# A four-layer graph network on one core: the last layer's products spread over the sixteen stripes of the next graph's first layer

**Profile.** How to read it: one execution, slowest core, us unless ns; L and a number is a source line. 1 busy time by engine, 2 the same in 40 slices (tenths; PEclk the granted TensorE clock), 3 DMA queues, 4 the chain that set the end, 5 groups by cost and what they waited for, 6 DMA issues and landing times.

```text
span 2680.1 us, 42816 instructions
## 1 busy us (share of the span) xinstructions
PE 2184.2 (81%) x12528; PEld 1044.1 (39%) x12612; DVE 1305.3 (49%) x2669; ACT 953.0 (36%) x1964; POOL 603.7 (23%) x596
## 2 busy tenths in 40 slices
PE   4789887998779977898878978799877998789820
PEld 2345343543345343443434534354333534345310
DVE  6931278113962149512692127811396215941259
ACT  5821257102751047410582126610275104831101
POOL 2510034100530015200351004310053002420045
PEclk9989999999989999999998999999998998999965
DMA  8900778026850459306690077702685055920531
GB/s 221 313 36 16 276 225 260 1 112 222 269 175 16 187 165 303 107 16 236 191 304 32 16 283 229 249 1 114 221 270 173 16 206 171 308 77 16 212 134 63
DMA packets 372601, 431.60 MB, mean 161 GB/s; under 512 B 21106, under 2 KB 284276, under 8 KB 355956
## 3 DMA queue, kind: packets, MB, share of 16 engines
q1 hardware_dynamic: 369760, 420.33, 47.7%
q10 hardware_dynamic: 2708, 9.44, 1.1%
HBM read 417.11 MB, written 12.58 MB: 160 GB/s over the span
## 4 chain that ended last, share of the span: by engine, by line
PE 57%; DMA 17%; DVE 9%; issue 8%; ACT 5%; POOL 2%; SPq 1%; ACTq 0%; DVEq 0%; POOLq 0%
PE acc L462 13%; DMA col_ring<-adj 10%; PE acc L424 8%; PE acc L425 8%; PE acc L426 8%; DMA pair<-adj 7%; PE side L362 4%; PE acc L479 4%; PE acc L373 4%; ACT gate L624 2%; PE side L414 2%; DVE pair L816 1%; PE side L394 1%; DVE at L817 1%; PE side L380 1%
## 5 line engine op out<-in xcount | busy, mean ns | idle before, releaser
L362 PE MATMUL side<-ident,col_ring 128*128 128x128 f32 x2048 | 343.9, 292 | 219.9 <-DVE at L817 106.6
L1194 POOL TENSOR_TENSOR pair<-pair,gate 128x512 f32<-128x512 f32 x256 | 325.5, 1272 | 869.6 <-DVE pair L816 841.7
L462 PE MATMUL acc<-at,xs 128*64 128x512 f16 x3072 | 386.4, 410 | 79.3 <-DVE xs L910 65.2
L362 PEld LDWEIGHTS side<-ident,col_ring 128*128 128x128 f32 x2048 | 223.5, 145 | 507.1 <-DMA col_ring<-adj 254.9
L816 DVE TENSOR_TENSOR pair<-row_ring,side 128x512 f32<-128x512 f32 x512 | 350.1, 684 | 98.0 <-issue 57.0
L424 PE MATMUL acc<-at,pair 128*128 128x512 f16 (+1 forms) x1024 | 388.3, 379 | 0.0
L425 PE MATMUL acc<-at,pair 128*128 128x512 f16 (+1 forms) x1024 | 388.1, 379 | 0.0
L426 PE MATMUL acc<-at,pair 128*128 128x512 f16 (+1 forms) x1024 | 388.1, 379 | 0.0
L621 ACT ACTIVATE at<-side 128x512 f32 (+1 forms) x512 | 305.5, 597 | 219.5 <-PE side L362 208.7
L817 DVE TENSOR_TENSOR at<-side,at 128x512 f32 (+1 forms) x512 | 349.5, 683 | 0.0
L373 PE MATMUL acc<-pair,v 128*64 128x512 f32 x1024 | 286.6, 648 | 24.8 <-POOL v L1207 23.6
(11 more groups left out here) (143 smaller groups left out, 1889.2 us busy)
## 6 DMA issues: line engine op xcount, KB each, us to landing
col_ring<-adj SPq DMA_DIRECT2D x512, 256.0 KB, 4.8
row_ring<-adj SPq DMA_DIRECT2D x512, 256.0 KB, 4.7
pair<-adj SPq DMA_DIRECT2D x64, 1024.0 KB, 7.8
row_ring<-adj SPq DMA_DIRECT2D x32, 1024.0 KB, 6.6
col_ring<-adj SPq DMA_DIRECT2D x32, 1024.0 KB, 7.3
x<-x_in SPq DMA_DIRECT2D x8, 512.0 KB, 5.2
x_all<-x ACTq DMA_DIRECT2D x8, 512.0 KB, 3.5
y_all<-y ACTq DMA_DIRECT2D x8, 512.0 KB, 3.9
```

Source lines behind the costliest of these rows:

```text
L362: mm = nc.tensor.transpose(turn[:, q % 2, t * P:(t + 1) * P], col_ring[:, q, t, :], ident[:, :])
L462: mm = nc.tensor.matmul(acc[g * C:(g + 1) * C, home, :], xs[:, i, part_ * C:(part_ + 1) * C], at[:, h, i, c:c + W], start=(first and n == ...
L1194: nc.gpsimd.tensor_tensor(k, k, gate[:, 0, :], ALU.mult).then_inc(k_done[q], 1)
```

**Old kernel.**

| | value |
|---|---|
| time, median of 3 runs (lowest to highest) | 2685.4 us (2676.93 to 2688.44) |
| the profiled execution | 2681.96 us |
| its span | 2680.1 us |
| TensorE matmul busy | 2184.2 us (81%) |
| VectorE busy | 1305.3 us (49%) |
| ScalarE busy | 953.0 us (36%) |
| GpSimd busy | 603.7 us (23%) |
| mean granted TensorE clock | 0.936 of full |
| HBM read | 417.11 MB |

**Computes.**

```python
# layer 0
Ws = 0.5 * (W + swapaxes(W, -1, -2)); A = sigmoid(U @ U.T)
K = Ws * A[None]; deg = maximum(K.sum(-1), 1e-12); d = rsqrt(deg)
K = K * d[:, :, None] * d[:, None, :]
y0 = w_scale * einsum('bnm,bmc->bnc', K, x)
# layer 1: three times  h = relu(adj @ (h @ W + b)), then (h @ Wout + bout) * mask
# layer 2
y2 = einsum('bmn,bmo->bno', adj, x @ weight) + bias
# layer 3
y = matmul(adj, x) + x
y = matmul(y, weight) + bias
y = y / maximum(norm(y, axis=2), 1e-12)
mean, var = masked statistics of y over all graphs and nodes
y3 = relu(((y - mean) / sqrt(var + 1e-5) * gamma + beta) * mask)
```

**Change tried.** TensorE's work of layer 3 of graph b - 1 is now woven with all 16 stripes of layer 0 of graph b, written out instead of in a hardware loop. `at_product` is cut into its two halves of six matmuls; stripe i carries the two halves for stripe i + 2, after its units 1 and 2. The addition of x follows stripes 1 and 2. The evacuation of layer 3's sums by ScalarE is in the last pair of stripes, and the projection follows layer 0's own projection. The bias, the norm and its scaling of y follow layer 0's normalization, on VectorE, ScalarE and GpSimd. The first graph keeps its loop for layer 0, and the last graph has layer 3 alone.

```diff
+            def layers_3_and_0(b):
+
+                pe.wait_ge(e_sum, b * 2 * EPI - 1)
+                unit(b, 0, 0)
+                pe.wait_ge(x_lo, b * 4 - 1 + OPEN)
+                for q in range(KP):
+                    at_product(0, q)
+                pe.wait_ge(e_sum, b * 2 * EPI)
+                unit(b, 0, 1)
+                for q in range(KP):
+                    at_product(1, q)
+                for i in range(T):
+                    n, s = b * T + i, i % 2
+                    for q in range(Q):
+                        if i > 0 or q > 1:
+                            unit(b, i, q)
+                        if q == 0 and i > 1:
+                            k_pair(n - 2, s, 1, first=(i == 2))
+                        elif q in (1, 2) and i + 2 < T:
+                            at_product(i + 2, q - 1)
+                        elif q == Q - 1 and i > 0:
+                            k_pair(n - 1, 1 - s, 0, first=(i == 1))
+                    if i == 1:
+                        pe.wait_ge(x_lo, b * 4 + OPEN)
+                    if i in (1, 2):
+                        add_x(i - 1)
...
                 project_halves(0, b, fold)
+                if with_y:
+                    project_halves(3, b - 1, l3ws)
...
             with pe.Fori(1, B) as b:
-                layer_3(b - 1, True)
-                layers_0_to_2(b)
-            layer_3(B - 1, False)
+                layers_3_and_0(b)
+                layers_0_to_2(b, True)
+            layer_3(B - 1)
...
# ScalarE
                     head(b, i, 2)
+                    if with_y:
+                        evacuate(b - 1, 3, s)
                     k_sum(b * T + i, s, 0)
...
                 for h in range(2):
                     norm_steps(b, 0, h)
+                if with_stats:
+                    y_norm(b - 1)
...
# VectorE
                 norm(b, 0)
+                if with_stats:
+                    y_norm(b - 1)
                 for c in range(Q):
                     message(b, 1, c)
...
# GpSimd
                 residual(b, 1)
                 if with_stats:
+                    y_norm(b - 1)
                     stats(b - 1)
```

More of the change, by code:

```diff
@@ L151, in build @@
         proj = sem("proj")
+        y_proj = sem("y_proj")
         hid_mm = sem("hid_mm")
@@ L244, in build @@
         xs32 = xs[:, :, :].rearrange("p t c -> p (t c)").bitcast(F32)
-        PRODS = 1 + KP
+        PRODS = KP
         def evacs(b, e, n):
@@ L395, in project_halves @@
                                                   start=True, stop=True)
-                    mm.then_inc(proj, 1)
+                    mm.then_inc(y_proj if e == 3 else proj, 1)
             def hidden(b, n):
@@ L483, in row_product, with at_product @@
                 mm.then_inc(l2_used, 1)
[L485 to L489, removed]
+            def at_product(i, q):
+                mm = x_pair(i, q, KP + q, first=(i == 0), last=(i == T - 1))
+                if q == KP - 1:
+                    mm.then_inc(at_used, 1)
+                elif i == T - 1:
+                    mm.then_inc(prod, 1)
             def add_x(q):
@@ L496, in add_x @@
                             t = (q + g * KP) * TQ + n
[L497 to L502, removed]
-                pe.wait_ge(x_lo, b * 4 + 3 + OPEN)
[L505 to L516, removed]
+                            nc.tensor.matmul(acc[g * C:(g + 1) * C, KP + q, n * P:(n + 1) * P],
+                                             xs[:, t, part_ * C:(part_ + 1) * C], ident16[:, :], start=False, stop=False)
@@ L517, in layer_3 @@
+            def layer_3(b):
+                pe.wait_ge(x_lo, b * 4 + 3 + OPEN)
+                for i in range(HALF):
+                    for q in range(KP):
+                        at_product(i, q)
+                pe.wait_ge(x_lo, b * 4 + 4 + OPEN)
                 for q in range(KP):
                     add_x(q)
-                if more:
-                    for q in range(2):
-                        unit(b + 1, 2, q)
+                for q in range(KP):
+                    for i in range(HALF, T):
+                        at_product(i, q)
@@ L522, in layer_3 @@
                 project_halves(3, b, l3ws)
-                if more:
-                    two_stripes(b + 1, 1, first=True)
+            def layers_3_and_0(b):
+                pe.wait_ge(e_sum, b * 2 * EPI - 1)
+                unit(b, 0, 0)
+                pe.wait_ge(x_lo, b * 4 - 1 + OPEN)
+                for q in range(KP):
+                    at_product(0, q)
+                pe.wait_ge(e_sum, b * 2 * EPI)
+                unit(b, 0, 1)
+                for q in range(KP):
+                    at_product(1, q)
[14 more added lines that the diff above has]
+                        add_x(i - 1)
@@ L538, in two_stripes, with layer_0, layers_0_to_2 @@
                             k_pair(n + s - 1, 1 - s, 0)
-            def layers_0_to_2(b):
-                n = b * T
+            def layer_0(b):
+                for k in range(2 * Q + 2):
+                    unit(b, k // Q, k % Q)
+                two_stripes(b, 1, first=True)
                 with pe.Fori(2, TP) as jj:
                     two_stripes(b, jj)
+            def layers_0_to_2(b, with_y=False):
+                n = b * T
                 k_pair(n + T - 2, 0, 1)
@@ L563, in layers_0_to_2 @@
                 x_pairs(1, HALF + 4, T)
-                if type(b) is not int:
+                if with_y:
                     pe.wait_ge(y_bias, b * 2 + OPEN)
@@ L594, in _ @@
             pe.wait_ge(const_made, 1)
-            for k in range(2 * Q + 2):
-                unit(0, k // Q, k % Q)
-            two_stripes(0, 1, first=True)
+            layer_0(0)
             pe.wait_ge(b0_in, 32)
@@ L630, in k_sum, with pair_of_stripes @@
                 nc.scalar.activation(k, k, ACT.Copy, accum_out=part[:, s, q:q + 1]).then_inc(k_summed, 1)
-            def pair_of_stripes(b, jj, last):
+            def pair_of_stripes(b, jj, last, with_y=False):
                 for s in range(2):
@@ L677, in evacuate @@
                         act.wait_ge(l2_used, (b + 1) * T + OPEN_L2)
+                elif c == 0:
+                    act.wait_ge(prod, (b + 1) * PRODS)
                 else:
-                    act.wait_ge(prod, b * PRODS + 1 + c + 1)
+                    act.wait_ge(at_used, (b + 2) * T)
                 to, home = (HT3, KP + c) if e == 3 else (0, c)
@@ L700, in stats, with y_norm, y_store @@
                 nc.scalar.activation(sq, sq, ACT.Square).then_inc(y_diff2, 1)
-            def layers_0_to_2(b, with_stats=False):
-                with act.Fori(2, TP - 1) as jj:
-                    pair_of_stripes(b, jj, False)
-                pair_of_stripes(b, TP - 1, True)
+            def y_norm(b):
+                for h in range(2):
+                    act.wait_ge(y_bias, b * 2 + h + 1 + OPEN)
+                    nc.scalar.activation(half(tmp, h), half(y, h), ACT.Square).then_inc(y_sq, 1)
+            def y_store(b):
+                act.wait_ge(y_done, b * 2 + 2)
+                act.dma_start(y_all[bass.ds(b, 1), :, :].rearrange("a p n -> p (a n)"), y[:, :]).then_inc(y_out, 16)
+            def layers_0_to_2(b, with_stats=False):
+                if with_stats:
+                    nc.scalar.activation(warm[:, :], ones[:, 0:1], ACT.Sigmoid)
+                    head(b, 0, 0)
+                    with act.Fori(0, TP - 1) as jj:
+                        pair_of_stripes(b, jj, False)
+                else:
+                    with act.Fori(2, TP - 1) as jj:
+                        pair_of_stripes(b, jj, False)
+                pair_of_stripes(b, TP - 1, True, with_y=with_stats)
                 nc.scalar.activation(warm[:, :], ones[:, 0:1], ACT.Sqrt)
@@ L720, in layers_0_to_2 @@
                 if with_stats:
+                    y_store(b - 1)
                     stats(b - 1)
@@ L739, in layers_0_to_2, with layer_3 @@
                 act.dma_start(x3_all[bass.ds(b, 1), :, :].rearrange("a p n -> p (a n)"), x[:, :]).then_inc(x3_out, 16)
[L741 to L745, removed]
+            def layer_3(b):
                 for c in range(KP):
                     evacuate(b, 3, c)
[L748 to L756, removed]
+                y_norm(b)
+                y_store(b)
             start_at_one(act, *gated)
@@ L848, in mean_x @@
                 nc.vector.tensor_scalar(mean[:, :], mean[:, :], -1.0 / C, None, ALU.mult).then_inc(cent_mean, 1)
-                dve.wait_ge(cent_mean, b + 1)
             def norm(b, e):
@@ L857, in scaled @@
                 def scaled(h):
-                    dve.wait_ge(proj, b * 8 + 2 * e + h + 1)
+                    dve.wait_ge(proj, b * 2 * EPI + 2 * e + h + 1)
                     if e == 0:
@@ L985, in layers_0_to_2 @@
             def layers_0_to_2(b, with_stats=False):
-                with dve.Fori(2, TP) as jj:
+                for s in range(2):
+                    stripe(b, 0, s, first=True, start=(s == 0))
+                mean_x(b)
+                with dve.Fori(1, TP) as jj:
```

(20 more changed lines are left out.)

**After the run.** New time over old: 0.949, so faster.

The changed kernel takes 2545.65 us (median of 4 runs, 2543.91 to 2551.97) against 2681.16 us (4 runs, 2674.34 to 2688.44): a ratio of 0.949, with a 95% interval of 0.947 to 0.952. That is 135.5 us less, or 19.4 us for each of the seven graphs whose first layer now carries the products. The forecast was 2590 us and at least 2555 us.

What follows compares the result with a forecast made beforehand. TensorE and layer 3's tail bound stripes 0 to 3, transfers the rest. Fourteen stripes at 7.5 us, two at 6.9 and 0.9 for x give 119.7 instead of 132.9 us; about 13.5 us a graph, some 95 over seven: 2590 us, range 2555 to 2645.

Steps and rivals of the forecast that it cites:

- which limits act, and the direction: Layer 0: TensorE, then layer 3's tail hold the first four stripes, transfers the next twelve; 0.88 chance of over 0.5% faster.
- TensorE's load: Layer 0 stripes: a 1.42 us product raises TensorE's work from 5.1 to 5.4 us to 6.5 to 6.8 us a stripe.
- the term for stalls: Layer 0's fourteen stripes with a product: 7.5 us each, against the transfers' 6.9 us, as three nearly full engines hand over.
- The forecast's 119.7 us: Layer 0 stretch from 644.1 to 777.0 us: fourteen stripes, last two and addition of x together, instead of 132.9 us.
- the addition: Addition of x within layer 0's stripes: 0.9 us a graph.
- The last two: Layer 0's last two stripes, without a product: 6.9 us each.
- the 6.9 us a stripe: Transfer-bound loop of layer 0 before the change: twelve stripes until 777.0 us, 6.9 us each.
- The work on y: After the change, layer 3's work on y has the following products to hide behind.
- Layer 3's projection: 3.6 us at clock 0.50, falling into the wait for layer 0's normalization before 787.4 us.
- The rival of the forecast: Layer 0: delayed transposes or written-out code make stripes 8.5 us or more; at 8.6 us near 2700 us; slower: 0.07.

**Why the prediction was wrong.**

**The main cause of the gain, 135.5 us.** Layer 3's products used to stand in front, in stripes 0 and 1 of the next graph's layer 0, where TensorE was nearly full and the DMA engines were busy 0.54 of the time. Spread over sixteen stripes, they run in time that TensorE had free while transfers and VectorE set the pace. That this is the larger share is shown by the changed kernel with the products alone put back in front, which took 2633.1 us, 87.5 us more. That the spread products are hidden but for little is shown by leaving two thirds of their matmuls out, which gave 2547.0 us instead of 2545.7. The other 50.0 us, from 2683.1 to 2633.1, come with the rest of the change, above all the evacuation, projection and work on y moved behind layer 0: stripes 2 and 3, between which they stood, fell from 21.1 to 13.5 us by it. (The two parts add up to 137.5 us, as the kernel before had a median of 2683.1 us beside these runs and of 2681.2 beside the first.)

**Right: which limits act, and the direction.** The forecast said that stripes 0 to 3 were held by TensorE and the tail of layer 3, and stripes 4 to 15 by the transfers with VectorE close behind. The windows after agree: DMA share 1.01 and 0.99 from stripe 2 to 13, VectorE waiting for 3.5 of 69.1 us. In the changed kernel TensorE has joined them: 48 of the 70 stripes 4 to 13 of seven graphs take its own 6.76 or 6.77 us, and the others are longer, among them one of 8.05 us in which the chain of waits goes to a late transfer; the mean is 6.90. The Trainium skill, "DMA: Bandwidth & Descriptors", Specifications, gives a limit of about 358 GB/s from HBM for one core; an estimate from that page would be 2.1 MB in 5.9 us a stripe. This case's traces stay below that: they reach 301 to 313 GB/s at a DMA share of 1.0, and the measurement decides, 6.7 to 7.0 us for 2.1 MB.

**Right: TensorE's load.** 6.5 to 6.8 us a stripe was forecast; without other holds it is 6.77 us (counted back from the two kernels in which the products had a third more and twice the matmuls) or 6.75 (from the chain of waits of the changed kernel).

**Wrong: the term for stalls.** The step that failed is "7.5 us for each of fourteen stripes with a product", 0.6 us above the transfers' pace, because three nearly full engines hand over through two halves of one buffer. The ten stripes 4 to 13 went from 6.82 to 6.90 us, so 0.08 us instead of 0.6. TensorE at 96% of its time hardly slowed the others: VectorE waited for only 3.5 of 69.1 us, so the transposes came nearly always in time. Work between units does delay something, but little: with a whole product, 1.42 us, in one gap the shortest stripe took 6.90 instead of 6.76 us and the kernel 2558.8 us, some 13 us more. With 6.9 in place of 7.5 the sum is 8.4 us a graph smaller, 111.3 instead of 119.7, and its gain 21.6 us a graph; measured were 19.4. The time would have been 2534 us, inside 0.5% of the measured 2545.7. The range's lower end, 2555 us, left no room for stalls that don't come.

**Errors that cancelled.** The forecast's 119.7 us reach from a point 20.5 us after the end of layer 2 (644.1 us in the kernel before) to the last `k_pair` of layer 0. Over this stretch the changed kernel takes 111.2 us in the mean of seven graphs. That agrees with the 111.3 us without stalls, but partly by luck. Stripes 4 to 13 took 69.0 us and not 75.0, and stripes 2 and 3 with the addition of x 14.3 and not 15.9: these are the stalls that didn't come, and the addition. Stripes 0 and 1 were put at 15.0 us although three of stripe 0's four units had been transposed at 644.1 us; 8.5 us of them remained, 6.5 less. The last two were put at 13.8 us, but take 19.3 us until the last `k_pair`, 5.5 more, in both kernels alike. Also, the graph that was read took 132.9 us over this stretch, where the mean of seven before is 130.6, so the gain is 19.4 us and not 21.6. And the 6.9 us a stripe came from a window that begins 5.4 us after stripe 4 (688.5 us) and ends some 5 us behind stripe 15; the two cancel, and the ten stripes 4 to 13 of that graph do take 6.9.

**Small terms.** The work on y after layer 0's normalization was forecast to hide behind the products that follow, those of layer 1; it does. The time from the first product to the first aggregation is 26.4 us, 26.8 before. A timeline of VectorE in the changed kernel shows its last piece done at 758.4 us and 9.38 us of idle time before the messages (the bracket is the idle time before the instruction and what ended it):

```profile
757.73 0.69 DVE L1065 TENSOR_TENSOR y<-y,rstd 128x512 f32<-128x512 f32 x1 [0.92 <-POOL rstd L1277]
767.80 0.69 DVE L969 TENSOR_TENSOR rows<-side,bias 128x512 f32<-128x512 f32 x1 [9.38 <-PE side L415]
```

Layer 3's projection was to fall into the wait for layer 0's normalization. It mostly does: from the last `k_pair` to layer 1 the mean went from 8.5 to 9.2 us, 0.7 us a graph that the forecast put at nothing. In two of the seven graphs the granted clock is 0.50, the 1.2 GHz level, in all of that stretch; there the two projections are longer than the wait, and it takes 11.39 us, with TensorE busy throughout (a window of the changed kernel):

```profile
1032.33:1043.72 11.39, 11.39 (x64) 11.27 (x65) 5.87 (x15) 2.69 (x5) 0.00 (x0) 0.50 0.08 33
```

The first unit of stripe 0, whose transposes the change brought 4.4 us earlier, was no part of the gain: with it put back behind the first product the kernel took 2543.5 us.

**The rival of the forecast**, stripes of 8.5 us or more from delayed transposes or from the written-out code, didn't come: even with every matmul of the products issued twice a stripe took 8.06 us, by plain load, and the code was written out in all of these kernels.

**What stays open.** Transfers (DMA share 0.99 to 1.02) and VectorE (idle for 3 to 5 us of 69) are both nearly full in stripes 4 to 13, and no run took one of them away. The last stripe but one, without a product, takes 6.47 us, so VectorE's own work is at most that. That the long stripes are the transfers' is read from TensorE's waits for the buffer of the column blocks, not tested. Why these waits grow when TensorE has less to do, so that there are stripes of 6.5 us and some of 7 to 10 among them and the mean stays at 6.75 to 6.96, is open too. Nor was the spreading tried with the tail of layer 3 left where it was, so the split into 87.5 and 50.0 us holds for one order of the two steps.

**What to carry to other kernels.**

Work for an engine with free time cost almost nothing in this loop, which another resource paced, up to the last few per cent: 0.08 to 0.15 us a stripe for 1.42 us of matmuls, at 96% busy. Add up each engine's own time for one turn of the loop and compare it with the pace; charge a stall only where a trace shows one, and keep the bottom of the range at the sum without it. Where an in-order engine is full in one stage while the transfers idle, look for its work that the next, transfer-bound stage can carry, in pieces short enough to fit between two units.

**What the runs showed of the hardware.**

- The knee is sharp. With TensorE's work at 6.77 us a stripe the loop took 6.90 in the mean, with single stripes from 6.76 to 8.05. With a third of a product more it took 7.20 and with twice the products 8.06, nearly every stripe the same to 0.01 us.
- The record of a product matmul (64 output rows, 512 columns, f16) lasts 379 ns, which says little of its price, since records overlap. By the two kernels with a third more and with twice the matmuls, one more costs 0.108 us. Matmuls over all 128 output rows with the same 512 columns start 0.216 us apart in the changed kernel's layer 1 (130 of them from 822.3 to 850.1 us), though their records last 379 ns too. The Trainium skill, "TensorEngine Tiling (Array Packing)", Theoretical Speedup, gives up to twice the rate where a dimension is at most 64; the trace agrees, with 0.108 against 0.216 us.
- Transposes issued before ScalarE was ready to read them only waited longer: issued 3.9 us earlier, stripes 0 and 1 took 3.5 us longer, and ScalarE took them up 13.96 us after the end of layer 2 either way.
